# Attention stack: row-tiled plain fp32 scores, outputs of two units normalised together, and a new order of calls

### Which function is being tuned?

```python
# layer 2 (code: 1): 16 heads of 16, keys are context and latents (256)
q = (latents @ q_w + q_b).reshape(b, k_len, NH, DH)
kv = (h @ kv_w + kv_b).reshape(b, p + k_len, NH, DH, 2)
attn = jnp.einsum('bkhd,bnhd->bhkn', q, kmat) / DH
attn = jax.nn.softmax(jnp.where(full_mask[:, None, None, :], attn, -jnp.inf), axis=-1)
attn_out = jnp.einsum('bhkn,bnhd->bkhd', attn, v)   # then out_w, residual, rmsnorm, MLP with gelu
# layer 3 (code: 2): 16 heads of 16, 128 keys, layernorm before, MLP after
# layer 4 (code: 3): 32 query heads of 8 on 8 key/value heads, 128 keys
scores = jnp.einsum('bkgld,bksd->bkgls', q, k) * scale + mask
attn = jax.nn.softmax(scores, axis=-1)
out = jnp.einsum('bkgls,bksd->bkgld', attn, v)      # then Wo, residual, layernorm
```

### Which lines change?

Scores in code layers 1, 2 and 3 become matmuls on a part of the 128 rows: 32 rows in layers 1 and 3, 64 in layer 2. The masks and the spread operands shrink to the heads of one such part. Consecutive matmuls lie on different rows. Layer 3 drops the split in high and low parts and uses plain fp32. In layers 1 and 3 the outputs of two units lie beside their sums in separate columns, and one reciprocal on 128 rows serves two units. `scores` now waits for both halves of the unit before. The order of the calls on all engines, and the PSUM banks used, are new.

```diff
@@ layout of tiles
-        q_m = carve("q_m", [B, FC, HT, TOK])
+        q_m = carve("q_m", [B, FC, 2, TOK])
-        k_m2 = carve("k_m2", [B, FC, HT, TOK])
-        q_st = carve("q_st", [B, GR3, TOK], F32R)
+        k_m2 = carve("k_m2", [B, FC, 4, TOK])
+        q_st = carve("q_st", [B, GR3 // 2, TOK])
+        k_m3 = carve("k_m3", [B, QUAD3, TOK])
-        k_hi_m = carve("k_hi_m", [B, KV3 * TOK], F32R)
-        k_lo_m = carve("k_lo_m", [B, KV3 * TOK], F32R)
@@ TensorE
-            def scores(layer, b, u, halves=(0, 1)):
+            def scores(layer, b, u):
+
                 n = number(layer, b, u)
-                for half in halves:
-                    if n > N0:
-
-                        pe.wait_ge(scaled_halves, 2 * (n - 1 - N0) + half + 1)
-                    (scores1, scores2, scores3)[layer - 1](b, u, half).then_inc(scores_halves, 1)
+                if n > N0:
+
+                    pe.wait_ge(scaled_halves, 2 * (n - N0))
+                for mm in (scores1, scores2, scores3)[layer - 1](b, u):
+                    mm.then_inc(scores_halves, 1)
@@ values
-                pe.wait_ge(o_copied, n)
+                if layer == 2 or u % 2 == 0:
+                    pe.wait_ge(o_copied, n)
@@ scores1
-                for j in range(2):
-                    mm = pe.matmul(ps_s[:, 0, half, j * KEYS1:(j + 1) * KEYS1],
-                                   q_m[:, b, t, part * 4 + half * 2 + j, :], ks[:, b, t, :], start=True, stop=True)
-                return mm
+                last = [None, None]
+                for e in range(2):
+                    for half in range(2):
+                        own = quadrant(part * 2 + half)
+                        last[half] = pe.matmul(ps_s[:, 0, half, e * KEYS1:(e + 1) * KEYS1], q_m[own, b, t, e, :],
+                                               ks[own, b, t, :], start=True, stop=True)
+                return last
@@ values1 (values3 likewise)
-                            mm = pe.matmul(ps_o[row_sum:row_sum + 32], ones_2[:, (1 - e) * DH:(3 - e) * DH], turned, **flags)
+                            mm = pe.matmul(ps_sums[row_sum:row_sum + 32], ones_2[:, (1 - e) * DH:(3 - e) * DH], turned, **flags)
@@ scores2
-                return pe.matmul(ps_s[:, 0, half, :], qs[:, b, t, :],
-                                 k_m2[:, b, t, half * 4:half * 4 + 4, :].rearrange("p h i -> p (h i)"),
-                                 start=True, stop=True)
+                return [pe.matmul(ps_s[:, 0, half, :], qs[HALF[half], b, t, :],
+                                  k_m2[HALF[half], b, t].rearrange("p h i -> p (h i)"), start=True, stop=True)
+                        for half in range(2)]
@@ scores3
-                for k, part in enumerate((k_hi_m, k_lo_m)):
-                    mm = pe.matmul(ps_s[:, 0, half, :], q_st[:, b, g, :], part[:, b, half * 512:(half + 1) * 512],
-                                   start=k == 0, stop=k == 1)
-                return mm
+                pair, e = divmod(g, 2)
+                last = [None, None]
+                for half in range(2):
+                    own = quadrant(e * 2 + half)
+                    last[half] = pe.matmul(ps_s[:, 0, half, :], q_st[own, b, pair, :],
+                                           k_m3[own, b].rearrange("p h s -> p (h s)"), start=True, stop=True)
+                return last
@@ VectorE
             def invert_sums(layer, b, u):
-                own, src, _ = rows_of(layer, u)
+                _, units = norm_of(layer, u)
                 dve.wait_ge(o_ready, number(layer, b, u) + 1)
-                nc.vector.reciprocal(sums_inv[own], src).then_inc(sums_inverted, 1)
+                nc.vector.reciprocal(sums_inv[:], ps_sums).then_inc(sums_inverted, units)
@@ copy_o
+                if layer == 2:
+                    nc.vector.tensor_tensor(att[:, b, at], ps_o, sums_inv[:], ALU.mult).then_inc(o_copied, 1)
+                else:
+                    for own, other in (HALF, HALF[::-1]):
+                        nc.vector.tensor_tensor(att[own, b, at], ps_o[own], sums_inv[other], ALU.mult).then_inc(o_copied, 1)
@@ spread_q1
-                mask = col[:, COLS["q1_mask"]:COLS["q1_mask"] + HT].unsqueeze(2).broadcast_to([P, HT, TOK])
+                mask = col[:, COLS["q1_mask"]:COLS["q1_mask"] + 2].unsqueeze(2).broadcast_to([P, 2, TOK])
@@ copy_q3 on VectorE
-                for g in range(GR3):
-                    own, other = HALF[g % 2], HALF[1 - g % 2]
-                    ins = low(q_st[other, b, g, :], src[own, g // 2 * TOK:(g // 2 + 1) * TOK], ALU.add,
-                              col_of("bq", g)[own], q_st[own, b, g, :])
-                copied(name, ins)
@@ copy_q3 on ScalarE
-                for g in range(GR3):
-                    own = HALF[g % 2]
-                    ins = nc.scalar.activation(q_st[own, b, g, :], src[own, g // 2 * TOK:(g // 2 + 1) * TOK], ACT.Identity,
-                                               bias=col_of("bq", g)[own], scale=1.0)
-                ins.then_inc(q3_hi_ready[b], 1)
+                for pair in range(GR3 // 2):
+                    ins = nc.scalar.activation(q_st[:, b, pair, :], src[:, pair * TOK:(pair + 1) * TOK], ACT.Identity,
+                                               bias=col_of("bq", pair), scale=1.0)
+                copied(f"q3_{b}", ins)
@@ order of calls, TensorE, one stretch of it
             turn(1, 0, 2, (1,))
-            scores(1, 1, 1, (0,))
             keys2()
+            scores(1, 1, 1)
+            v1(1)
+            turn(1, 0, 3, (1,))
+            turn(1, 0, 3, (0,))
+            scores(1, 1, 2)
             values(1, 0, 2)
-            turn(1, 0, 3, (1,))
-            scores(1, 1, 1, (1,))
-            turn(1, 0, 3, (0,))
-            x1(1)
-            scores(1, 1, 2, (0,))
             values(1, 0, 3)
-            keys3()
```

More of the change, by code:

```diff
@@ L40 @@
 KV3, DH3, GR3 = 8, 8, 4
+ROW_TILE = 32
+QUAD3 = ROW_TILE // DH3
 SCALE3 = float(DH3) ** -0.5
@@ L319, in xattn_stack, with norm_of @@
         HALF = (slice(0, P // 2), slice(P // 2, P))
[L321 to L325, removed]
+        def norm_of(layer, u):
+            return (u, 1) if layer == 2 else (u // 2, 2)
         PART = CH * SRC
@@ L605, in turn_tokens, with quadrant, scores1 @@
                 end(name, mm)
-            def scores1(b, u, half):
+            def quadrant(g):
+                return slice(g * ROW_TILE, (g + 1) * ROW_TILE)
+            def scores1(b, u):
                 t, part = divmod(u, 2)
@@ L739, in q3, with scores3 @@
                 end(f"q3_{b}", mm)
-            def scores3(b, g, half):
+            def scores3(b, g):
                 copied(f"q3_{b}")
                 pe.wait_ge(k3_m_ready[b], 1)
-                for k, part in enumerate((k_hi_m, k_lo_m)):
-                    mm = pe.matmul(ps_s[:, 0, half, :], q_st[:, b, g, :], part[:, b, half * 512:(half + 1) * 512],
-                                   start=k == 0, stop=k == 1)
-                return mm
+                pair, e = divmod(g, 2)
[5 more added lines that the diff above has]
+                return last
             def values3(n, b, g):
@@ L785, in _ @@
             start_sum(0)
+            out0(2, 3, 0)
             turn0(TAIL + 1)
-            out0(1, 2, 0)
+            start_sum(1)
+            out0(5, 6, 1)
             values0(TAIL)
             values0(TAIL + 1)
+            out0(1, 2, 0)
             out0(5, 6, 0)
+            out0(3, 4, 0)
             turn0(TAIL + 2)
-            out0(6, 7, 0)
+            out0(6, 7, 1)
             out0(0, 1, 0)
             turn0(TAIL + 3)
-            out0(3, 4, 0)
+            out0(4, 5, 0)
+            out0(6, 7, 0)
             values0(TAIL + 2)
[L797 to L801, removed]
             for loaded in (wa1_loaded, wa2_loaded, wa3_loaded):
@@ L810, in _ @@
             values0(TAIL + 3)
+            out0(7, PAIRS, 0)
+            out0(2, 3, 1)
+            out0(3, 4, 1)
+            out0(0, 1, 1)
             out0(4, 5, 1)
-            out0(0, 1, 1)
-            x1(0)
+            out0(1, 2, 1)
+            out0(7, PAIRS, 1)
             q1(0)
             k1(0)
-            out0(1, 2, 1)
-            out0(6, 7, 1)
-            out0(7, PAIRS, 1)
+            k1(1)
             scores(1, 0, 0)
+            q1(1)
+            scores(1, 0, 1)
             v1(0)
-            scores(1, 0, 1)
-            q1(1)
-            k1(1)
+            scores(1, 0, 2)
+            turn(1, 0, 0, (0,))
             turn(1, 0, 0, (1,))
-            turn(1, 0, 0, (0,))
-            scores(1, 0, 2)
+            scores(1, 0, 3)
+            turn(1, 0, 1, (1,))
+            x1(1)
+            turn(1, 0, 1, (0,))
+            x1(0)
             values(1, 0, 0)
[L828 to L831, removed]
+            values(1, 0, 1)
             scores(1, 1, 0)
-            values(1, 0, 1)
             turn(1, 0, 2, (0,))
             turn(1, 0, 2, (1,))
-            scores(1, 1, 1, (0,))
             keys2()
-            values(1, 0, 2)
-            turn(1, 0, 3, (1,))
```

(171 more changed lines are left out.)

180 lines of the change are left out of this document (74 added, 106 removed), and 12 rows, old and new, of the table USES.

### What does the profiler show before the change?

How to read it: one execution, slowest core, us unless ns; L and a number is a source line. 1 busy time by engine, 2 the same in 40 slices (tenths; PEclk the granted TensorE clock), 3 DMA queues, 4 the chain that set the end, 5 groups by cost and what they waited for, 6 DMA issues and landing times.

```text
span 248.7 us, 5361 instructions; the slowest of 8 cores (245.0 to 248.7 us)
## 1 busy us (share of the span) xinstructions
PE 227.7 (92%) x2124; PEld 189.4 (76%) x2124; DVE 161.7 (65%) x308; ACT 147.2 (59%) x412; POOL 84.3 (34%) x76
## 2 busy tenths in 40 slices
PE   7699999999999999999999999899978999888670
PEld 3588979899898888898878789777557898666450
DVE  2247675574655822459897974649974359999855
ACT  4338687769666464125656466236865149899830
POOL 6036469466393333136000301490030194000003
PEclk9799999999999999999999999999997999999997
DMA  6666495965200000039700000000000000000001
GB/s 144 210 145 213 134 273 105 262 215 165 113 3 0 4 0 0 3 126 270 282 0 3 1 3 3 0 0 3 1 3 0 0 3 0 3 1 3 0 3 42
DMA packets 4696, 17.02 MB, mean 68 GB/s; under 512 B 704, under 2 KB 2496, under 8 KB 4032
## 3 DMA queue, kind: packets, MB, share of 16 engines
q1 hardware_dynamic: 4672, 16.68, 23.2%
HBM read 16.42 MB, written 0.26 MB: 67 GB/s over the span
## 4 chain that ended last, share of the span: by engine, by line
PE 68%; DVE 20%; ACT 5%; DMA 3%; issue 2%; POOL 1%; SPq 0%; POOLq 0%; DVEq 0%; ACTq 0%
PE ps_w L425 8%; PE ps_t L490 6%; PE ps_w L437 5%; PE ps_t L479 5%; PE ps_s L457 5%; PE ps_s L613 5%; DVE probs L1132 4%; PE ps_s L666 4%; PE ps_t L574 4%; DVE negmax L1140 4%; DVE sums_inv L1147 3%; PE ps_w L512 3%; PE ps_w L589 3%; PE ps_w L675 3%; DMA z_raw<-ctx_dram 3%; PE ps_s L706 3%
## 5 line engine op out<-in xcount | busy, mean ns | idle before, releaser
L1598 ACT ACTIVATE probs<-probs,negmax 128x128 f32<-128x128 f32 (+1 forms) x128 | 44.1, 421 | 15.6 <-DVE negmax L1140 15.5
L1794 POOL TENSOR_TENSOR probs<-probs,rsum 128x1024 f32<-128x1024 f32 (+1 forms) x16 | 29.4, 1841 | 32.0 <-DVE rsum L997 29.4
L1802 POOL TENSOR_SCALAR var_eps<-mv 128x1 f32<-128x1 f32 (+1 forms) x10 | 2.3, 234 | 108.3 <-DVE mv L1091 73.1
L1543 ACT ACTIVATE probs<-ps_s,negmax 128x256 f32<-128x256 f32 x64 | 29.8, 482 | 13.3 <-DVE negmax L992 10.5
L1605 ACT COPY pt<-ps_t 128x512 f32<-128x512 f32 x40 | 22.1, 584 | 14.8 <-PE ps_t L574 14.7
L1140 DVE TENSOR_REDUCE negmax<-probs 128x4 f32<-128x512 f32 (+1 forms) x40 | 26.1, 674 | 0.3
L1147 DVE RECIPROCAL sums_inv<-ps_s 64x128 f32<-64x128 f32 (+1 forms) x20 | 19.1, 954 | 10.2 <-PE ps_s L720 3.7
L574 PE MATMUL ps_t<-ident,probs 128*128 128x128 f32 x160 | 22.6, 278 | 0.6 <-ACT probs L1598 0.6
L425 PE MATMUL ps_w<-z_hi,w_hi 128*128 128x256 f32 x64 | 20.0, 313 | 2.1 <-DVE z_lo L1023 2.1
L574 PEld LDWEIGHTS ps_t<-ident,probs 128*128 128x128 f32 x160 | 17.8, 141 | 5.2 <-issue 2.5
L1784 POOL TENSOR_TENSOR w_lo<-w_raw,w_hi 128x1024 fp32r<-128x1024 f32 x7 | 16.6, 2371 | 13.0 <-ACT w_hi L1522 13.0
(11 more groups left out here) (148 smaller groups left out, 537.3 us busy)
## 6 DMA issues: line engine op xcount, KB each, us to landing
w_raw<-w_dram SPq DMA_DIRECT2D x7, 768.0 KB, 7.4
m_w<-wm_dram SPq DMA_DIRECT2D x2, 2048.0 KB, 13.5
a_w<-wa_dram SPq DMA_DIRECT2D x2, 1024.0 KB, 5.4
row<-rows_dram SPq DMA_DIRECT2D x1, 1376.0 KB, 7.9
w_raw<-w_dram SPq DMA_DIRECT2D x3, 256.0 KB, 5.9
a_w<-wa_dram SPq DMA_DIRECT2D x1, 704.0 KB, 4.1
wo<-wo_t_dram SPq DMA_DIRECT2D x1, 512.0 KB, 3.3
z_raw<-x_dram SPq DMA_DIRECT2D x1, 256.0 KB, 2.8
```

Of the source, the lines that this page charges most:

```text
L1543: ins = nc.scalar.activation(probs[:, slot, j * LEN:(j + 1) * LEN], ps_s[:, n % 2, h, it * LEN:(it + 1) * LEN], ACT.Exp, bias=negmax[:, sl ...
L1598: ins = nc.scalar.activation(part, part, ACT.Exp, bias=negmax[:, n % 4, j:j + 1], scale=1.0)
L1794: nc.gpsimd.tensor_tensor(pv, pv, rsum[:, n % 4, first:4].unsqueeze(2).broadcast_to(list(pv.shape)), ALU.mult).then_inc(probs_ready, 1)
```

### How fast was the old version?

| | us |
|---|---|
| median of 3 runs | 250.26 (250.24 to 250.35) |
| profiled execution, its own time | 250.49 |
| profiled span, slowest core | 248.7 |
| spans of the 8 cores | 245.0 to 248.7 |
| PE busy | 227.7 (92%) |
| VectorE busy | 161.7 (65%) |
| ScalarE busy | 147.2 (59%) |
| GpSimd busy | 84.3 (34%) |
| chain that ended last | PE 68%, VectorE 20%, ScalarE 5%, DMA 3% |

### What happened to the run time?

Faster: a run takes 1.0% less time than it did.

| | before | after |
|---|---|---|
| median, us | 250.31 (250.24 to 250.37) | 247.62 (247.51 to 248.24) |
| ratio | | 0.990 (0.988 to 0.992) |
| profiled span, slowest core, us | 248.7 | 246.5 |
| spans of the 8 cores, us | 245.0 to 248.7 | 242.1 to 246.5 |
| PE busy, us | 227.7 (92%) | 221.8 (90%) |

What follows compares the result with a forecast made beforehand. TensorE was taken to bound layers 1 and 2, VectorE and ScalarE together layer 3. Gains of 6 us and 3 us made 9: 250.3 to about 241.0 us, range 236.5 to 246.0.

Steps and rivals of the forecast that it cites:

- Row-tiled plain fp32 matmuls run side by side: Layers 1 and 2: a unit's scores fall from 1.73 to about 0.92 us and from 1.72 to about 0.91.
- Six of the 9.7 us of TensorE's scores in layers 1 and 2 come out: Layers 1 and 2: 6 of 9.7 us counted as gain, as VectorE, nearly as loaded in layer 1, takes over.
- Layer 3 gains 3 us through VectorE: Layer 3: of 6.6 us of VectorE work saved, 3 us counted as gain, since ScalarE is just as full.
- ScalarE would bound layer 3: Layer 3: ScalarE is full, 3.99 of 4.00 us beside VectorE's 3.87, and loses only a few query copies.
- Layer 3's scores cost nothing more: Layer 3: four fp32r passes, 0.94 us, become four paired fp32 passes, about 0.91 us; no gain on TensorE.
- The tail stays: After the last exponentials: the work is serial and keeps its length, so no gain was counted.

Runs made afterwards that it cites:

- the first experiments: Kernel before, in its old order, with row tiling alone, paired normalisation alone, or both: 251.6, 249.4 and 251.3 us, ratios 1.008, 0.999 and 1.007.

### Why was the prediction wrong?

- **Row-tiled plain fp32 matmuls run side by side: right, but they gain less than forecast.** Forecast from the half-height scores of layer 0, a ratio of 0.53, giving 0.91 to 0.92 us for a unit; measured 1.11 us in layers 1 and 3 and 1.15 in layer 2, a ratio of 0.64 to 0.67. In layers 1 and 2 that takes 7.2 us off TensorE's scores, where 9.7 were forecast. TensorEngine Tiling (Array Packing) in the Trainium skill, section Key Properties, says that different tiles can load weights and multiply in parallel; by that, the trace agrees.
- **Six of the 9.7 us of TensorE's scores in layers 1 and 2 come out: wrong, and the step that failed most.** Up to layer 2's MLP the lead is 2.5 us (185.0 against 182.5 us on cores of whole clock). With the row tiling alone, in the old order, TensorE lost 4.2 us of work in layer 1's attention and the stage 0.7 us; its idle time rose from 0.2 to 3.7 us. TensorE, busy for 37.3 of 37.5 us, was not the only bound: VectorE was at 33.3, and each unit passes from scores to scaling, maximum, exponentials, transposes, copy and values in turn. The prediction named VectorE's load, but worked out neither the 6 us from it nor the hand-overs. Row tiling and pairing together, still in the old order, gain 2.2 us up to this point, and the new order adds nothing to that: its attention in layer 1 is 2.5 us shorter again (33.4 against 35.9 us), but the first scores begin later, behind a key projection of 1.7 us that was moved ahead of them.
- **Layer 3 gains 3 us through VectorE: wrong.** Pairing the outputs alone changed nothing (ratio 0.999, 0.995 to 1.003). From layer 2's MLP to the end before took 60.0 us and after 59.6. With row tiling and pairing but the old order this stretch took 61.8 us, and with row tiling alone 62.0: the tiling costs 2 us there, and the new order takes them back. That order moves two units' scores ahead of the MLP's first product, and the way from layer 2's MLP to the first exponential grows by 3.1 us (185.0 to 204.0 us, then 182.5 to 204.6). Putting the product first again brought the last gelus 1.7 us sooner, counted from layer 2's MLP, but not the first exponential. The block of exponentials then shrinks from 30.2 to 25.3 us, nearly all of it ScalarE at work: 2.2 of the 4.9 us were waits of ScalarE, 0.8 are saved in the copies of the queries, and 1.0 are two copies of transposes that moved into the tail. The tail grows from 10.8 to 12.2 us. That ScalarE would bound layer 3 was right; that the order would reach this bound, and what it would pay for it, was not looked at.
- **Layer 3's scores cost nothing more: wrong in size.** 0.94 became 1.11 us, and with the hand-over by halves gone the block of exponentials took 32.1 us instead of 30.2 in the old order.
- **The tail stays: wrong.** It grew by 1.4 us; on ScalarE the copies of the last two units' transposes now all come after the last exponential.
- **The granted clock was left out.** The new kernel lost it more often: 24 of 32 core spans (eight cores in four executions) have a mean of 0.988 or less, where the kernel before, in the series of the first experiments, has 73 of 192. In its profiled execution it was at half clock for 6.8 us on four of eight cores, which end at 244.9 to 246.5 us where the three that kept it end at 242.1 to 242.8. The kernel before had such losses too (246.5, 246.7 and, on its slowest core, 248.7 us, beside five at 245.0 to 245.7), so this explains the spread of the cores but little of the shortfall: even between undisturbed cores the gain is only 2.9 us.

The main cause of the measured 2.7 us in place of 9 is that the freed time of one engine became waiting time in a chain of hand-overs: of 7.2 us off TensorE's scores in layers 1 and 2, 2.5 us arrive at layer 2's MLP, and behind it 0.4 us are gained where 3 were forecast. Without the new order the two parts gained nothing: 251.3 us, ratio 1.007 (1.003 to 1.010), and on cores whose clock stayed whole a median span of 244.9 us against 245.2, with 242.6 for the whole change. What they gained by layer 2's MLP they lost behind it, and there the new order, which lets scores and scaling run ahead of ScalarE, is worth 2.2 us. TensorEngine Tiling (Array Packing) in the Trainium skill, section PSUM Bottleneck, warns that tiling speeds up TensorE but not the emptying of PSUM; by that, the trace agrees: with row tiling alone 2.0 us of TensorE's new waits in layer 1 were for the scaling out of PSUM.

Not settled: which of the moved calls earns the 2.2 us behind layer 2's MLP, whether the order needs the pairing (it was not run without it), and why the clock fell on some cores and not on others doing the same work.

### What carries over to other kernels?

Before counting freed time as gain, find the next full resource in that stage: here 4.2 us off an engine that was 99% busy gave 0.7 us, because another stood at 89% and the hand-overs between them were serial. An instruction that needs two buffers at once, where the old one took them one by one, can give back what it saves: here TensorE waited 2.0 us for them in one stage and 1.7 us in another. Look at who frees the buffers. When the order of work is changed with the costs, measure the costs in the old order as well: it tells whether the instruction or the order earns the time. Compare there the cores whose clock stayed whole as well as the slowest core: the old order looked 0.7% slower by the slowest core and was level by the others.

### What did the runs show of the hardware?

- The clock fell although no idle stretch was long: in after, TensorE stood for 0.6, 0.8 and 1.0 us among work, and then four cores were granted half clock for 6.8 us. With those three places filled by small matmuls no core fell there in the profiled execution, and over four executions 7 of 32 core spans had a mean clock of 0.988 or less, where it had been 24 of 32. Row-tiled scores stood between the places, so it isn't shown that idle time alone did it.
- With row tiling in the old order the clock fell more often than without: 53 of 72 core spans had a mean of 0.988 or less with the tiling alone and 58 of 80 with both parts, against 31 of 80 with the pairing alone and 73 of 192 in the kernel before. The runs don't tell the tiled matmuls from the idle time that comes with them.
- With full-height scores in the new order the granted clock read 0.81 on all eight cores through the whole of 215 to 240 us, neither of the two usual levels. TensorE: Matmul & The Clock Gate in the Trainium skill, section Seeing it yourself, tells of a peak-current limiter that takes a whole die to 13/16 (81.2%); by that, the trace agrees in the figure and in that whole dies have it. No other profiled kernel of this study shows that level, though all keep eight cores at work. One execution of the kernel before, not profiled, took 279.7 us with a mean granted clock of 0.82 to 0.83 on the four cores of one die and 0.988 or more on the other.
- A reciprocal of 128 columns takes the same on 64 rows (955 ns) as on 128 (950 ns).
